# A kernel of two attention-and-mixture layers: order of small steps at two borders, and the banks of the last key scores

**Trace summary.** How to read it: one execution, slowest core, us unless ns; L and a number is a source line. 1 busy time by engine, 2 the same in 40 slices (tenths; PEclk the granted TensorE clock), 3 DMA queues, 4 the chain that set the end, 5 groups by cost and what they waited for, 6 DMA issues and landing times.

```text
span 582.0 us, 16549 instructions
## 1 busy us (share of the span) xinstructions
PE 491.7 (84%) x5882; PEld 282.3 (49%) x5882; DVE 462.5 (79%) x1284; ACT 397.3 (68%) x949; POOL 349.7 (60%) x508
## 2 busy tenths in 40 slices
PE   3667888889886798998988997888888877999996
PEld 1344555556554453443433443555555553455553
DVE  4578778987876859889899786889999987776663
ACT  3335787878879558897977886777777744565561
POOL 5854566665756718788888687776878853001000
PEclk9967999999977889999999997989999979999999
DMA  7366313331201000000000003333333300001001
GB/s 202 94 150 171 69 47 80 93 94 34 51 1 41 1 1 1 1 1 1 2 0 2 0 2 91 92 93 92 90 90 90 72 2 1 19 18 36 18 18 37
DMA packets 30301, 29.07 MB, mean 50 GB/s; under 512 B 4312, under 2 KB 26768, under 8 KB 30240
## 3 DMA queue, kind: packets, MB, share of 16 engines
q1 hardware_dynamic: 28272, 25.84, 17.6%
q0 software_dynamic: 1104, 2.23, 1.6%
q10 hardware_dynamic: 864, 0.20, 0.2%
HBM read 9.11 MB, written 2.10 MB: 19 GB/s over the span
## 4 chain that ended last, share of the span: by engine, by line
PE 50%; DVE 19%; ACT 11%; issue 7%; SPq 7%; DMA 5%; POOL 2%; ACTq 0%; DVEq 0%; POOLq 0%
SPq L280 6%; DVE X L1171 5%; PE PO L1506 4%; DMA Qst<-QS 4%; PE PB L1835 3%; PE M L1354 2%; PE PA L1836 2%; PE PB L1836 2%; PE PA L1835 2%; PE PO L1768 2%; PE M L1578 2%; PE M L1713 2%; ACT Eq L566 2%; ACT xn L376 2%; DVE rowmax L1021 2%
## 5 line engine op out<-in xcount | busy, mean ns | idle before, releaser
L819 POOL TENSOR_SCALAR_AFFINE_SELECT Eq<-Eq 128x512 f32<-128x512 f32 x128 | 81.3, 660 | 61.8 <-ACT Eq L497 61.8
L497 ACT ACTIVATE Eq<-PB 128x512 f32<-128x512 f32 x128 | 69.6, 601 | 23.4 <-PE PB L1473 23.4
L744 POOL TENSOR_TENSOR rstd<-veps,halfneg 128x4 f32<-128x4 f32 x33 | 33.6, 1018 | 74.8 <-DVE veps L924 72.9
L1021 DVE TENSOR_REDUCE rowmax<-PA 128x4 f32<-128x512 f32 x86 | 57.1, 685 | 23.2 <-PE PA L1464 13.6
L566 ACT ACTIVATE Eq<-PO,G 128x128 f32<-128x128 f32 x256 | 69.8, 403 | 6.8 <-PE PO L1641 5.4
L856 POOL TENSOR_TENSOR Eq<-Eq 128x512 f32<-128x512 f32 x48 | 59.9, 1272 | 10.7 <-ACT Eq L566 10.2
L376 ACT ACTIVATE xn<-X,shift,rstd 128x128 f32<-128x128 f32 (+1 forms) x132 | 54.4, 491 | 10.2 <-POOL shift L746 9.7
L1506 PE MATMUL PO<-Eq,Vpad 128*32 128x128 f32 x1024 | 47.2, 297 | 13.3 <-ACT Oraw L482 10.3
L1171 DVE SCALAR_TENSOR_TENSOR X<-PA,G,X 128x128 f32<-128x128 f32 x160 | 43.1, 341 | 2.6 <-PE PA L1641 2.4
L1171 DVE SCALAR_TENSOR_TENSOR X<-PB,G,X 128x128 f32<-128x128 f32 x160 | 42.9, 339 | 0.8 <-PE PB L1641 0.5
L1506 PEld LDWEIGHTS PO<-Eq,Vpad 128*32 128x32 f32 x1024 | 24.9, 114 | 25.9 <-POOL Eq L819 6.4
(11 more groups left out here) (335 smaller groups left out, 1486.3 us busy)
## 6 DMA issues: line engine op xcount, KB each, us to landing
Kst<-KS SPq DMA_DIRECT2D x64, 128.0 KB, 2.8
Qst<-QS SPq DMA_DIRECT2D x64, 128.0 KB, 2.7
ctxg<-in_ctxT SPq DMA_DIRECT2D x17, 256.0 KB, 2.9
out_x<-X SPq DMA_DIRECT2D x8, 256.0 KB, 2.3
We<-in_We POOLq DMA_DIRECT2D x1, 1280.0 KB, 8.4
X<-in_x SPq DMA_DIRECT2D x2, 256.0 KB, 4.2
Qst<-mT SPq DMA_DIRECT2D x32, 8.0 KB
k<-in_k POOLq DMA_DIRECT2D x1, 256.0 KB, 4.4
```

Source lines behind the costliest of these rows:

```text
L497: nc.scalar.activation(Eq[c % NE][:, :, :].rearrange("s q t -> s (q t)"), PB[c % 2][:, :], ACT.Exp)\
L819: g_.affine_select(out=Eq[c % NE][:, :, :], in_=Eq[c % NE][:, :, :], compare_op=ALU.is_ge, fill=0.0, base=0, pattern=[[0, QUADS], [1, T]], ...
L1021: v.reduce_max(rowmax[:, b, i, :], PA[c % 3][:, :].rearrange("t (q s) -> t q s", q=QUADS), AX.X)\
```

**Timings so far.**

- median of 3 runs: 588.81 us (586.0 to 592.18)
- profiled execution: 583.87 us, span 582.0 us
- busy, share of the span: PE 84%, DVE 79%, ACT 68%, POOL 60%
- softmax attention without maxima, then the border to the mixture: about 174 to 206 us
- end of linear attention and the border to the MLP: about 464 to 489 us

**Task.**

```python
x = x + tanh(g_xattn[0]) * softmax_attention(layernorm(x), ctx)     # 16 heads of 8, causal
x = x + tanh(g_ffn[0])   * mixture(layernorm(x))                    # 20 experts, the top 2 of each token
x = x + tanh(g_xattn[1]) * causal_linear_attention(layernorm(x), ctx)
x = x + tanh(g_ffn[1])   * mlp(layernorm(x))                        # 256 -> 512 -> 512 -> 128, weights +1 or -1, relu
```

**Modification.**

- `Eq`, the ring of exponentials, is used in 6 buffers instead of 4 (`NE`).
- Once the maxima are over, the odd pairs of key scores go to `PA0` and `PA1` and the even ones to `PB0` and `PB1` (`key_banks`), and TensorE waits for the exponentials of the pair before the last one instead of those of the last one.
- `weights_scaled` moves from slots 64 to 68 to the first slot of groups 3 to 7, `weights_high` from slots 65 to 69 to slots 62 to 66, `weights_low` from slots 66 to 70 to slots 64 to 68.
- In the last group of linear attention, `ln_stats(0)` moves from slot 1 to slot 3, `power` from 3 to 4 and `ln_norm(0)` from 4 to 5. `x_lo(0)` moves from behind the last slot into it, ahead of a pair of reciprocals. On ScalarE the first `relu_hi` moves ahead of `ln_norm(1)`.
- TensorE's wait for all exponentials stands ahead of the first mixture products.

```diff
--- before.py
+++ after.py
@@ -48,7 +48,7 @@
 EPS = 1e-5
 NEG = -1e30
 EXTRA = 1
-NE = 4
+NE = 6
 NE4 = 8
 BUFS = 3
 LEAD = 4
@@ -240,6 +240,12 @@
                 return [tile[:, :, :] for tile in (LOG, PRB, TMP, MARK)] + [ONE[:, 0:GB, :]]
             one, two, both = (M1[:, 2 * GB * E * r:2 * GB * E * r + width * E].rearrange("t (s e) -> t s e", e=E) for r in range(3))
             return [one, one, two, both, ONE[:, 0:width, :]]
+
+        LAST_MAXIMA = 8 * GROUPS - 8 - LEAD
+
+        def key_banks(pair):
+
+            return (PA0, PA1) if pair > LAST_MAXIMA and pair % 2 else (PB0, PB1)
 
         def batch_of(n):
 
@@ -494,7 +500,7 @@
                     act.wait_ge(S["pb_ps"], done + 1)
                     if done >= NE:
                         act.wait_ge(S["pv_done"], done + 1 - NE)
-                    nc.scalar.activation(Eq[c % NE][:, :, :].rearrange("s q t -> s (q t)"), PB[c % 2][:, :], ACT.Exp)\
+                    nc.scalar.activation(Eq[c % NE][:, :, :].rearrange("s q t -> s (q t)"), key_banks(8 * n + pair)[c % 2][:, :], ACT.Exp)\
                       .then_inc(S["e_exp"], 1)
 
             act.wait_ge(S["w_queries"], W_OWN)
@@ -536,10 +542,10 @@
                     gate_exp(0)
                 if p == 7 and 2 <= n:
                     normalised_out(n - 2)
-                if n == GROUPS and p < EQUADS:
-                    weights_scaled(p)
-                if n == GROUPS and 1 <= p <= EQUADS:
-                    weights_high(p - 1)
+                if p == 0 and 3 <= n < 3 + EQUADS:
+                    weights_scaled(n - 3)
+                if 8 * GROUPS - 2 <= s < 8 * GROUPS - 2 + EQUADS:
+                    weights_high(s - (8 * GROUPS - 2))
                 if n == GROUPS and p == 6:
                     inputs_high(0)
                 if n == GROUPS and p == 4:
@@ -663,7 +669,7 @@
                         nc.scalar.copy(E4[c % NE4].rearrange("s i t -> s (i t)"), RING[c % 4][:, :])\
                           .then_inc(S["p4_cp"], 1)
                     if n is None:
-                        if p == 4:
+                        if p == 5:
                             ln_norm(0, LN4, None, None)
                         continue
                     if p == 0 and not known(n, 1):
@@ -706,8 +712,8 @@
                     ln_norm(n + 2, n + (LN4 + 2), "t4_ps", n + 2)
 
             x_hi(0)
+            relu_hi(u0h, "l1_ps", "u0_hi", 0)
             ln_norm(1, LN4 + 1, "t4_ps", 1)
-            relu_hi(u0h, "l1_ps", "u0_hi", 0)
             with act.Fori(0, GROUPS - 2) as n:
                 mlp_group(n, True)
             mlp_group(GROUPS - 2, False)
@@ -891,7 +897,7 @@
                         lin_phi_k(n, u, t)
                     if p == 5 and n is not None:
                         power(n + (LN3 + 1))
-                    if p == 3 and n is None:
+                    if p == 4 and n is None:
                         power(LN4)
 
             for g in range(GROUPS):
@@ -1144,8 +1150,8 @@
                         gate_stage(0, k)
                 if n == GROUPS and p == 2:
                     ln_stats(2, LN2 + 2)
-                if n == GROUPS and 2 <= p <= EQUADS + 1:
-                    weights_low(p - 2)
+                if n == GROUPS and p < EQUADS:
+                    weights_low(p)
                 if n == GROUPS and p == 7:
                     inputs_low(0)
                     prepare_rest()
@@ -1298,10 +1304,12 @@
                         denominators(n, u)
                     if n is None:
 
-                        if p == 1:
+                        if p == 3:
                             ln_stats(0, LN4)
                         if p == 5:
                             ln_stats(1, LN4 + 1)
+                        if p == 7:
+                            x_lo(0)
                         if p >= 6:
                             invert(1 - u, 2 * p - 12, 2 * p - 10)
 
@@ -1309,7 +1317,6 @@
                 mix_group(g)
 
             attention_schedule(dve, linear_group, step, 5)
-            x_lo(0)
             normalise4(GROUPS - 1, (GROUPS - 1) % 2)
 
 
@@ -1470,7 +1477,7 @@
 
                 u, b, i = n % BUFS, pair // 2, 2 * (1 - pair % 2) + j
                 rows = slice(ROWS * i, ROWS * i + ROWS)
-                last = mm(PB[j][:, q * T:(q + 1) * T], Kst[u][rows, q, cols_of(b)], Qst[u][rows, q, cols_of(b)],
+                last = mm(key_banks(8 * n + pair)[j][:, q * T:(q + 1) * T], Kst[u][rows, q, cols_of(b)], Qst[u][rows, q, cols_of(b)],
                           start=True, stop=True, tile_position=(rows.start, 0))
                 if q == QUADS - 1:
                     last.then_inc(S["pb_ps"], 1)
@@ -1483,9 +1490,13 @@
                 if keys:
                     if keys[1] == 0:
                         pe.wait_ge(S[f"m_in{keys[0] % BUFS}"], uses(keys[0]) * 64)
-                    done = keys[0] * 16 + 2 * keys[1]
-                    if done >= 2:
-                        pe.wait_ge(S["e_exp"], done)
+                    at = keys[0] * 8 + keys[1]
+                    if at == LAST_MAXIMA + 1:
+                        pe.wait_ge(S["pa_free"], GROUPS * 16)
+                    if at > LAST_MAXIMA + 1:
+                        pe.wait_ge(S["e_exp"], 2 * at - 2)
+                    elif at >= 1:
+                        pe.wait_ge(S["e_exp"], 2 * at)
                 for q in range(QUADS):
                     for j in range(2):
                         if maxima:
@@ -1806,11 +1817,11 @@
 
             out_by_token(GROUPS - 1)
             pe.wait_ge(S["pa_free"], GROUPS * 16)
+            pe.wait_ge(S["e_exp"], GROUPS * 16)
             pe.wait_ge(S["x_high"], 1)
             pe.wait_ge(S["x_low"], 1)
             for_vector(0, 0)
             out_by_feature(GROUPS - 1)
-            pe.wait_ge(S["e_exp"], GROUPS * 16)
             for_vector(0, 1)
             gate_hidden(1)
             project_out(GROUPS - 1)
```

**Effect.** The edit saved 0.6% of the run time.

| | before | changed |
|---|---|---|
| median of 20 runs each | 587.66 us | 584.13 us |
| ratio, 95% interval | | 0.994 (0.9914 to 0.9966) |
| profiled execution, span | 583.87 us, 582.0 us | 587.96 us, 585.9 us |

The kernel became 0.6% faster, about 3.5 us. One run of the changed kernel took 784.33 us at a mean clock of 0.58 where its others had 0.93 or more; the ratio leaves it out. So the spans can't be subtracted. The stretches between fixed instructions can be compared one by one. The marks used here are VectorE's additions of the attention's output to `X` (one for each of the 8 groups, `X<-XB,M`), its first and last denominators in linear attention (`phiQ,M`) and the first addition of the MLP's output.

What follows compares the result with a forecast made beforehand. At two borders every engine waits for another in turn, so shortening such a chain shortens the kernel. Net 2.1 us at the first and 2.9 at the second make 5.0 us: 588.8 becomes 583.8 us, range 579 to 588.

Steps and rivals of the forecast that it cites:

- second border: End of linear attention, up to the MLP: TensorE's wait for VectorE and the delayed low half shorten, together 2.9 us less.
- The statistics: End of linear attention: TensorE waits 2.70 us for VectorE, which computes statistics first; moving them later gives 1.4 us less.
- The low half and the relu: End of linear attention: the first rows' low half no longer stands behind a 1.74 us reciprocal; about 1.1 us gained.
- The 0.4 us set down for the clock: End of linear attention: a shorter wait may also keep the clock up, counted as 0.4 us.
- The first border: Between softmax attention and the mixture: 3.3 us less, net 2.1 us after 1.2 us lost to the moved scalings.
- VectorE goes on 2.6 us sooner: Softmax attention's end: VectorE's 2.67 us wait for transposes behind ScalarE's scalings and splits goes, so it continues 2.6 us sooner.
- the fifth low half: Softmax attention's end: the fifth low half of the mixture weights, 0.68 us on VectorE, leaves the stretch behind the transposes.
- The cost of the scalings: Softmax attention: five scalings, about 0.55 us each, move where ScalarE and TensorE have little room; 1.2 of 2.7 us lost.
- The six buffers: Buffers of exponentials in softmax attention: they bring nothing, since TensorE's own order already covers their wait.
- The four banks: Softmax attention's end: they take away the exponentials' wait for key scores, 0.48 us a pair, so these keep step.

**Why the prediction was right, and where not.**

The forecast was 583.8 us, 5.0 less than before, within 579 to 588; measured were 584.13 us, a ratio of 0.994, about 3.5 us less. Its larger term, 2.9 us for the end of linear attention, held; its smaller one, 2.1 us for the border between softmax attention and the mixture, did not show in the time. That the figure itself came within 0.4 us is partly luck: the kernel before took 587.66 us over 20 runs and not the 588.81 it was reckoned from, which made up for 1.15 us of the gain that did not come. The chance of 0.58 had been given to a change within 1%.

**The main cause is the second border**, the end of linear attention. With its edits alone the kernel took 583.17 us beside 585.88 for the kernel before (ratio 0.9946, 0.9915 to 0.9978), and the stretch from linear attention's last denominators on VectorE to the MLP's first output took 33.35 us instead of 36.23; in the changed kernel it is 33.13. The four profiled kernels without any of these edits took 36.04 to 36.23 us there, the four with all of them 33.13 to 33.40. The forecast was 2.9 us, the measured 2.9 to 3.1.

**The statistics.** The step was: TensorE waits for a VectorE that does statistics, so 1.4 us. Its wait fell from 2.70 to 1.23 us, 1.47 us, as said. In the one profile that has this move alone the stretch was only 0.65 us shorter, and the MLP's first products ran at the low clock there (0.63 us each instead of 0.38; from their start to the first output 17.01 us at a mean clock of 0.82, instead of 15.93 at 1.00).

**The low half and the relu.** The step was: the low half of the first rows no longer stands behind a reciprocal, and a relu goes ahead of a normalisation, about 1.1 us. With these edits alone the stretch took 34.87 us, 1.36 less. At one and the same clock (0.90 to 0.91) it was 36.23 us before, 34.87 with this part alone and 33.35 with both, so 1.36 us for this part and 1.52 for the statistics, near the 1.1 and 1.4 forecast. The 0.4 us set down for the clock did not come as such: with both parts the clock was 0.90 in one profile and 0.95 in the other, for 33.35 and 33.13 us.

**The first border, the step that failed** is "VectorE goes on 2.6 us sooner": the prediction held that VectorE waits for transposes which stand behind ScalarE's scalings and splits, and that without these the wait is gone. ScalarE was indeed freed: the pairs of exponentials went from 2.05 to 1.45 us each. But the transposes read the raw output, and ScalarE makes that behind the normalisation of the third group. This now waited 1.18 us for GpSimd's power and shift, the small steps that make its factors from VectorE's statistics. The statistics were ready 1.7 us before GpSimd took up the power: it was masking a pair of exponentials. Counted from the sixth of VectorE's 8 additions of the attention's output to `X`, the shift was ready after 8.24 us where it had been ready after 8.67 before, and ScalarE, which used to come to it only after 9.52 us, could gain no more than about 1.2 us. VectorE reached the reciprocals behind the transposes after 13.50 us instead of 14.74, 1.24 us sooner, and the seventh addition a further 0.6 us sooner (12.88 us behind them instead of 13.51), near the 0.68 forecast for the fifth low half. With the splits put back in their old slots the two were 1.5 and 0.1 us, and from the sixth to the eighth addition it took 36.02 us, so moving the splits was neither gain nor loss.

Behind that, TensorE needs both VectorE's seventh addition and ScalarE's last raw output to start the last transposes of softmax attention. It started them 27.22 us behind the sixth addition instead of 29.07, 1.85 us sooner. Of this 0.7 us went back up to the eighth addition, 8.85 us at a clock of 0.70 instead of 8.14 at 0.77. So the sixth to the eighth addition fell from 37.2 to 36.1 us: 1.1 us, where 3.3 had been forecast. In the four profiles without edits there it took 36.95 to 37.56 us, in the three with all or all but the splits 35.94 to 36.07.

**The cost of the scalings**, forecast at 1.2 us, was nothing: softmax attention at its steady pace, from the first to the fifth addition, took 76.36 us with them and 76.38 without. ScalarE had the room, busy 62.75 us of these. I had added a share of their duration without a row that showed ScalarE on the path.

**The six buffers** were forecast to bring nothing; no run tested them by themselves. **The four banks** were to keep the exponentials in step. Alone they gave a ratio of 1.0008 (0.9972 to 1.0043), and TensorE's last transposes started 29.30 us behind the sixth addition, no sooner than before (29.07). With the moved scalings and splits and six buffers alone they started after 29.26 us, no sooner either, though the seventh addition was 3.7 us sooner: the raw output came as late as before. Only both together, with six buffers, gave 27.2 us.

**The 1.1 us of the first border is not in the time.** With its edits alone the kernel took 1.0034 (1.0006 to 1.0061) of the time before. Its profile has 112.87 us from the first to the last denominators of linear attention instead of 108.74, with nothing changed there but the clock, 0.92 instead of 0.95. The four profiled kernels without the first border's edits have 108.7 to 109.0 us there, the six with some or all of them 109.3 to 112.9. Splitting the edits in two did not show which brings it: the four banks alone had 109.7, the moved scalings and splits alone 110.6, the changed kernel with the splits put back 110.3. That these edits make linear attention slower on the whole is argued from ten single profiles, and why they should is open.

**What to carry to other kernels.**

Take the engine that gets free and ask what it will wait for next, by its own queue: an engine relieved of enough work to gain 2.6 us gained 1.2 and idled 1.2, because a third engine masked tiles ahead of the small step that it waited for. Where an engine needs the ends of two chains, here an addition and a raw output, shortening one alone brings nothing (3.7 us sooner on one, none at the wait), and two edits that each measure as nothing can be worth 1.8 us together. Work put into a stage at its steady pace costs its duration only if its engine ends the waits there; here five operations cost nothing. Where two profiles differ by no more than the runs scatter (here 583.6 to 595.5 us for the kernel before), compare stretches between the same instructions, at the same clock, and not the spans.

**What the runs showed of the hardware.**

The same program, from the fifth to the sixth addition of softmax attention, took 19.53 us at a mean granted clock of 1.00, 21.21 at 0.84 (twice), 22.32 at 0.77 and 23.72 at 0.71 (this last one with the four banks alone, whose first odd pair comes behind this stretch): more than the first border's whole gain, by the clock alone. The clock is 2.4 GHz or 1.2 GHz, and the mean says how much of the stretch had which. A wait of TensorE does not by itself decide whether the clock is low: behind the same 1.65 us idle the MLP's first products took 0.38 us each in the kernel before and 0.63 us with the statistics moved alone. How long it stayed low differed between profiles of the same instructions. The Trainium skill, "TensorE: Matmul & The Clock Gate", "Part 1: The HAM clock gate", says that the gate grants half or full rate by how busy TensorE has been, watched on a grid that does not start with the kernel, so that the same kernel varies; these durations agree with that.

GpSimd's masks slowed while VectorE prepared the last block's weights. From the timeline of the changed kernel, GpSimd and VectorE:

```profile
201.56 5.31 POOL L825 TENSOR_SCALAR_AFFINE_SELECT Eq<-Eq 128x512 f32<-128x512 f32 x6 [0.39 <-ACT Eq L503]
...
203.96 1.65 DVE L986 TENSOR_SCALAR w<-k,fac 128x2048 f16<-128x2048 uint8 x1
```

Six masks took 5.31 us, 0.89 each, against a mean of 0.66 over the kernel, with no gap between them, so in these 5.31 us more banks could not have made the pairs faster. The Trainium skill, "SBUF — State Buffer", section "SBUF: two separate sides", says that GpSimd and some instructions of VectorE take one pair of ports in turn, for a whole instruction each; the longer masks agree with that, and no run here took the VectorE work away to show it.
